# Loading the constants and making the masks inside the first stage of a transformer layer

## The diff under test

load_constants is gone. Stage A issues its first two input loads, then SyncE waits for GpSimd's fills and issues the loads in two lists: early (what stage A multiplies with or adds) and late (what later stages use, and fc1_b), then the swapped masks. GpSimd makes the masks in stage A's block. ScalarE and TensorE wait for the masks at their start, ScalarE for all early loads ahead of each hT eviction, TensorE ahead of the first weight matmul of each chunk, VectorE ahead of each split that adds a bias. fc1_b's transpose and its copy come last on TensorE and VectorE in stage A, in one of its PSUM banks, and SyncE's waits at the end of the stage take in the late loads and the swapped masks. The diff, with the removed body of load_constants cut (it stands above):

```diff
@@ -74,7 +74,7 @@
         queue.dma_start(v_in[:, slot, tiles], values[:, tiles]).then_inc(loaded[slot], 16)
 
 
-def stage_a(nc, x, scratch, const, keep):
+def stage_a(nc, x, w, scratch, const, keep):
 
     xn_dram, q_dram, k_dram, v_dram = scratch
     UNITS = 17
@@ -105,8 +105,12 @@
         cT = sb("cT", [P, CH])
         parts = sb("parts", [P, RING, PARTS, CH], F32R)
         vt = sb("vt", [P, 2, TPC, H * HD])
+        b1_rows = sb("b1_rows", [E * F // P, P])
         banks = ctx.enter_context(nc.psum_tensor("a_banks", [P, 8, CH], F32))
 
+        blank, made, swapped, b1_turned = sem("w_blank"), sem("w_made"), sem("masks_swapped"), sem("b1_turned")
+        early_in, late_in = sem("w_early_in"), sem("w_late_in")
+        early, late = constant_loads(w, const, b1_rows)
         x_in = [sem(f"x_in{i}") for i in range(2)]
         norm_step = sem("norm_step")
         var_ready = sem("var_ready")
@@ -132,6 +136,17 @@
         def _(sp):
             for n in range(2):
                 sp.dma_start(xs[:, n], x_chunks[n]).then_inc(x_in[n], 16)
+            sp.wait_ge(blank, 1)
+            with nc.allow_non_contiguous_dma(reason="short vectors, one value per partition"):
+                for dst, src in early:
+                    sp.dma_start(dst, src).then_inc(early_in, 16)
+                for dst, src in late:
+                    sp.dma_start(dst, src).then_inc(late_in, 16)
+            sp.wait_ge(made, 5)
+            for m in ("later_col", "later_row"):
+                for half in range(2):
+                    sp.dma_start(const[m + "_swapped"][half * HALF:(half + 1) * HALF, :],
+                                 const[m][(1 - half) * HALF:(2 - half) * HALF, :]).then_inc(swapped, 16)
             for c in range(NCH):
                 u, b, cc = c % 2, c // (NCH // B), c % (NCH // B)
                 sp.wait_ge(xn_ready, c + 1)
@@ -163,6 +178,33 @@
                 sp.wait_ge(v_stored[n], 16 * NCH)
             for n in range(RING):
                 sp.wait_ge(parts_stored[n], 16 * PARTS * (NQK // RING) * NCH)
+            sp.wait_ge(late_in, 16 * len(late))
+            sp.wait_ge(swapped, 16 * 4)
+
+        @block.gpsimd
+        def _(pool):
+            pool.memset(const["ident"][:, :], 0.0)
+            pool.memset(const["later_row"][:, :], 0.0)
+            pool.memset(const["later_col"][:, :], 0.0)
+            pool.memset(const["identb"][:, :], 0.0)
+            pool.memset(const["wu"][:, :, :], 0.0)
+            pool.memset(const["vb"][:, :], 0.0)
+            pool.memset(const["upper"][:, :], 1.0)
+            pool.memset(const["eps"][:, :], EPS)
+            pool.memset(const["ones"][:, :], 1.0).then_inc(blank, 1)
+            pool.wait_ge(blank, 1)
+            for m in ("ident", "identb"):
+                pool.affine_select(out=const[m][:, :], in_=const[m][:, :], compare_op=ALU.not_equal, fill=1.0, base=0,
+                                   pattern=[[-1, P]], channel_multiplier=1).then_inc(made, 1)
+
+            pool.affine_select(out=const["later_col"][:, :], in_=const["later_col"][:, :], compare_op=ALU.is_ge, fill=NEG, base=0,
+                               pattern=[[-1, P]], channel_multiplier=1).then_inc(made, 1)
+
+            pool.affine_select(out=const["later_row"][:, :], in_=const["later_row"][:, :], compare_op=ALU.is_ge, fill=NEG, base=0,
+                               pattern=[[1, P]], channel_multiplier=-1).then_inc(made, 1)
+
+            pool.affine_select(out=const["upper"][:, :], in_=const["upper"][:, :], compare_op=ALU.is_ge, fill=0.0, base=0,
+                               pattern=[[1, P]], channel_multiplier=-1).then_inc(made, 1)
 
         @block.vector
         def _(dve):
@@ -210,6 +252,7 @@
                 src = banks[:, QK[r] % 8, :]
                 dve.wait_ge(copied, unit(c, QK[r]))
                 if r < NQK // 2:
+                    dve.wait_ge(early_in, 16 * len(early))
                     dve.scalar_tensor_tensor(out=parts[:, slot, 1, :], in0=src,
                                              scalar=const[("qb", "kb")[r // 2]][:, r % 2:r % 2 + 1], in1=high,
                                              op0=ALU.add, op1=ALU.subtract).then_inc(lo_ready, 1)
@@ -232,6 +275,8 @@
                     chunk(i, u, True)
             chunk(NCH // 2 - 1, 0, True)
             chunk(NCH // 2 - 1, 1, False)
+            dve.wait_ge(b1_turned, 1)
+            dve.tensor_copy(const["b1T"][:, :], banks[:, (UNITS - 2) % 8, 0:P])
 
         @block.scalar
         def _(act):
@@ -253,6 +298,7 @@
                     elif k < 4:
                         out = hT[:, k - 2, :]
                         how = {"scale": const["ln1w"][:, k - 2:k - 1], "bias": const["ln1b"][:, k - 2:k - 1]}
+                        act.wait_ge(early_in, 16 * len(early))
                     elif k == C_UNIT:
                         out = cT[:, :]
                     elif k in QK:
@@ -271,6 +317,7 @@
                     act.wait_ge(unit_ready, c * UNITS + (k + 1 + 2 * UNITS))
                     act.activation(out, src, ACT.Identity, **how).then_inc(copied, 1)
 
+            act.wait_ge(made, 5)
             root(0, 0, 0)
             root(0, 0, 1)
             with act.Fori(0, NCH // 2 - 1) as i:
@@ -281,6 +328,7 @@
 
         @block.tensor
         def _(pe):
+            pe.wait_ge(made, 5)
             with pe.Fori(0, NCH // 2) as i:
                 for u in range(2):
                     c = i * 2 + u
@@ -295,6 +343,7 @@
                         if k in (0, 2):
                             pe.wait_ge((xn_ready, hn_ready)[k // 2], c + 1)
                         if k == C_UNIT:
+                            pe.wait_ge(early_in, 16 * len(early))
                             pe.wait_ge(copied, unit(c, 3))
                         if k == QK[NQK // 2]:
                             pe.wait_ge(copied, unit(c, C_UNIT))
@@ -329,6 +378,9 @@
                                         last = pe.matmul(out, hT[:, h, tokens], const["vw"][:, h, :],
                                                          start=h == 0, stop=h == KD - 1)
                         last.then_inc(unit_ready, 1)
+            pe.wait_ge(late_in, 16 * len(late))
+            pe.wait_ge(copied, unit(NCH - 1, UNITS - 1))
+            pe.transpose(banks[:, (UNITS - 2) % 8, 0:P], b1_rows[:, :], const["ident"][:, :]).then_inc(b1_turned, 1)
 
 
 PAIRS = GH // 2
@@ -1444,86 +1496,22 @@
             expert(E // 2 - 1, 1, False)
 
 
-def load_constants(nc, w, const, b1_rows):
...
+def constant_loads(w, const, b1_rows):
+
+    halves = "(h p) n -> p h n"
+    early = [(const["wd"][:, :, 0:DC], w["W_dq"].rearrange(halves, p=P)),
+             (const["wd"][:, :, DC:2 * DC], w["W_dkv"].rearrange(halves, p=P))]
+    early += [(const[name][:, :], w[key].rearrange("(h p) -> p h", p=P))
+              for name, key in (("ln1w", "ln1_w"), ("ln1b", "ln1_b"), ("qb", "q_b"), ("kb", "k_b"))]
+    early += [(const[name][:, :, :], w[key].rearrange(halves, p=P)) for name, key in (("qw", "q_w"), ("kw", "k_w"), ("vw", "v_w"))]
+    early += [(const["wu"][0:DC, 0, :], w["W_uq"]), (const["wu"][DC:2 * DC, 1, :], w["W_uk"]), (const["wu"][DC:2 * DC, 2, :], w["W_uv"])]
+    late = [(b1_rows[:, :], w["fc1_b"].rearrange("e (f p) -> (e f) p", p=P))]
+    late += [(const[name][:, :, :], w[key].rearrange(halves, p=P)) for name, key in (("ow", "o_w"), ("Wo", "W_o"), ("rw", "router_w"))]
+    for name, key in (("ln2w", "ln2_w"), ("ln2b", "ln2_b"), ("ob", "o_b")):
+        late.append((const[name][:, :], w[key].rearrange("(a d) -> a d", a=1).to_broadcast([P, D])))
+    v_bias = w["v_b"].rearrange("(g h d) -> h d g", h=GH, d=HD)
+    late += [(const["vb"][h * VW:h * VW + HD, :], v_bias[h]) for h in range(GH)]
+    return early, late
 
 
 def layer(nc, x, w, out):
@@ -1542,8 +1530,6 @@
         const = {n: ctx.enter_context(nc.sbuf_tensor(f"c_{n}", s, F32)) for n, s in shapes.items()}
         for n in ("identb", "later_col", "later_col_swapped", "later_row", "later_row_swapped"):
             const[n] = ctx.enter_context(nc.sbuf_tensor(f"c_{n}", [P, P], BF16))
-        with nc.sbuf_tensor("b1_rows", [E * F // P, P], F32) as b1_rows:
-            load_constants(nc, w, const, b1_rows)
         last = (ctx.enter_context(nc.sbuf_tensor("pv_last", [P, S], F32)), ctx.enter_context(nc.sbuf_tensor("rden", [P, S], F32)),
                 ctx.enter_context(nc.sbuf_tensor("sums", [P, GH * S // P], F32)), ctx.enter_context(nc.sbuf_tensor("rec", [P, GH * S // P], F32)))
         with ExitStack() as early:
@@ -1551,7 +1537,7 @@
             ks = early.enter_context(nc.sbuf_tensor("ks", [P, SLOTS, PAIRS, S], F32R))
             v_in = early.enter_context(nc.sbuf_tensor("v_in", [P, SLOTS, S // P, GH * HD], F32))
             loaded = [early.enter_context(nc.semaphore(f"loaded{i}")) for i in range(SLOTS)]
-            stage_a(nc, x, (xn_dram, q_dram, k_dram, v_dram), const, (qs, ks, v_in, loaded))
+            stage_a(nc, x, w, (xn_dram, q_dram, k_dram, v_dram), const, (qs, ks, v_in, loaded))
```

## The computation

```python
xn = layernorm(x)                                  # no weights
# attention 1
c_q, c_kv = xn @ W_dq, xn @ W_dkv                  # 256 -> 64
Q, K, V = c_q @ W_uq, c_kv @ W_uk, c_kv @ W_uv     # 64 -> 16 heads x 16
out1 = causal_attention(Q, K, V) @ W_o
# attention 2 and experts, on xn
h = layernorm(xn) * ln1_w + ln1_b
q, k, v = h @ q_w + q_b, h @ k_w + k_b, h @ v_w + v_b
hidden = xn + causal_attention(q, k, v) @ o_w + o_b
xt = layernorm(hidden) * ln2_w + ln2_b
out2 = hidden + experts(xt, xt @ router_w, fc1_w, fc1_b, fc2_w, fc2_b)
return x + out1 + out2
```

## Where the time went without the edit

| what | value |
|---|---|
| time, median of 3 | 2394.55 us (2393.84 to 2403.82) |
| the profiled execution, its span | 2398.3 us |
| TensorE matmul busy | 2246.4 us (94%) |
| VectorE busy | 1878.7 us (78%) |
| ScalarE busy | 1511.6 us (63%) |
| GpSimd busy | 496.1 us (21%) |

### One profiled run, no edit

How to read it: one execution, slowest core, us unless ns; L and a number is a source line. 1 busy time by engine, 2 the same in 40 slices (tenths; PEclk the granted TensorE clock), 3 DMA queues, 4 the chain that set the end, 5 groups by cost and what they waited for, 6 DMA issues and landing times. The chain is left out here.

```text
span 2398.3 us, 47343 instructions
## 1 busy us (share of the span) xinstructions
PE 2246.4 (94%) x18025; PEld 1343.6 (56%) x18025; DVE 1878.7 (78%) x3723; ACT 1511.6 (63%) x3190; POOL 496.1 (21%) x405
## 2 busy tenths in 40 slices
PE   4995999999999999999999999999996787999997
PEld 2553545544545454455445454454444676999997
DVE  3552998998998989989999899899824796666664
ACT  2541387787787877877878778778772212545443
POOL 0001000120201201202001001011004304777765
PEclk9997699999999999999999999999987798999999
DMA  5997325254253352541533525515015454444541
GB/s 154 292 270 225 36 28 64 30 68 57 31 74 46 47 64 34 68 56 29 73 46 46 64 34 68 60 24 74 11 20 162 147 167 115 109 110 120 126 117 32
DMA packets 145221, 203.78 MB, mean 85 GB/s; under 512 B 61227, under 2 KB 108033, under 8 KB 136705
## 3 DMA queue, kind: packets, MB, share of 16 engines
q1 hardware_dynamic: 132736, 191.11, 40.6%
q0 software_dynamic: 12288, 10.05, 3.1%
HBM read 134.24 MB, written 71.83 MB: 86 GB/s over the span
## 5 line engine op out<-in xcount | busy, mean ns | idle before, releaser
L686 DVE TENSOR_REDUCE rowmax<-m_banks 128x1 f32<-128x512 f32 (+3 forms) x2560 | 1377.3, 602 | 135.3 <-PE m_banks L613 83.1
L654 ACT ACTIVATE probs<-s_banks 128x512 f32<-128x512 f32 (+3 forms) x2560 | 1182.3, 540 | 325.9 <-PE s_banks L601 162.7
L601 PE MATMUL s_banks<-qs,ks 50*128 50x512 f32 (+3 forms) x2560 | 852.7, 432 | 8.7 <-ACT probs L654 5.8
L613 PE MATMUL m_banks<-ks,qs 48*128 48x512 f32 (+3 forms) x2560 | 830.1, 432 | 28.9 <-PEq L88 21.7
L601 PEld LDWEIGHTS s_banks<-qs,ks 50*128 50x128 f32 x2560 | 409.7, 186 | 388.4 <-ACT probs L654 373.3
L634 PE MATMUL v_bank<-probs,vs 128*32 128x512 f32 (+3 forms) x5120 | 608.1, 547 | 0.3
L613 PEld LDWEIGHTS m_banks<-ks,qs 48*128 48x128 f32 x2560 | 422.4, 189 | 235.8 <-DVE rowmax L686 183.4
L547 POOL CAST nparts<-negmax 128x16 fp32r<-128x16 f32 x64 | 12.6, 196 | 1176.3 <-DVE negmax L692 1176.3
L1433 PE MATMUL e_banks<-w_parts,hid_parts 128*128 128x256 f32 x1536 | 192.3, 287 | 1.6 <-DVE hid_parts L1352 1.4
L573 PE MATMUL m_banks<-c_identb,c_later_row 64*128 64x64 bf16 x1024 | 192.6, 197 | 0.0
L573 PE MATMUL m_banks<-c_identb,c_later_row_swapped 64*128 64x64 bf16 x1024 | 192.3, 197 | 0.0
(11 more groups left out here) (186 smaller groups left out, 1871.4 us busy)
## 6 DMA issues: line engine op xcount, KB each, us to landing
w<-in_L_ffn_fc_w SPq DMA_DIRECT2D x32, 1024.0 KB
qs<-q_scratch SPq DMA_DIRECT2D x96, 256.0 KB, 8.3
ks<-k_scratch SPq DMA_DIRECT2D x96, 256.0 KB, 10.1
q_scratch<-parts SPq DMA_DIRECT2D x64, 256.0 KB, 4.3
k_scratch<-parts SPq DMA_DIRECT2D x64, 256.0 KB, 4.5
v_scratch<-vt SPq DMA_DIRECT2D x16, 512.0 KB, 7.7
v_in<-v_scratch SPq DMA_DIRECT2D x32, 256.0 KB, 11.1
qs<-mrows SPq DMA_DIRECT2D x512, 2.0 KB
```

The costliest lines, as they stand in the source:

```text
L601: ins = pe.matmul(bank, ks[rows, slot, h // 2, k * P:(k + 1) * P], qs[rows, slot, h // 2, q * CH + first:(q + 1) * CH], start=True, stop=n ...
L613: ins = pe.matmul(bank[:, 0:width], qs[rows, slot, h // 2, t * P:(t + 1) * P], ks[rows, slot, h // 2, c * CH:c * CH + width], start=True, ...
L654: act.activation(probs[:, n % PR, 0:width], s_banks[:, (NS * group + n) % SRING, 0:width], ACT.Exp, scale=SCALE).then_inc(p_ready, 1)
L686: dve.tensor_reduce(out, scores, AX.X, ALU.max).then_inc(m_used, 1)
```

## A guess before measuring

The prediction took the kernel as serial behind the first input issue, with nothing overlapping ahead of it. Terms: -17.7 + 0.2 + 0.2 = -17.3 us, from 2394.55 to 2377.3 us (-0.72%), range 2373 to 2383 us.

## On the chip

Faster: a run takes 0.56% less time than it did.

| what | before | after |
|---|---|---|
| time, median of 20 executions each | 2394.02 us (2386.89 to 2405.16) | 2383.89 us (2369.86 to 2398.53) |
| ratio | | 0.9944, 95% interval 0.9928 to 0.9961 |
| span of the profiled execution | 2398.3 us | 2385.4 us |

Faster by 0.56% by the ratio, or 13.4 us (9.3 to 17.2), 10.1 us between the two medians; forecast were 17.3 us. The median stands 0.9 us above the top of the stated range, the ratio applied to the earlier median of 2394.55 us gives 2381.1 us, inside it.

What follows compares the result with a forecast made beforehand.

Steps and rivals of the forecast that it cites:

- The shift of the issue: Entry of the first stage: the first input loads are issued at about 0.80 us instead of 18.54, removing 17.7 us.
- The early constants arrive just in time for hT: First stage: 12 early constants are there by about 13.4 us, hT needs them 13.6 us after the input issue; 0.2 us charged.
- Late loads and swaps hold SyncE until about 17 us without harm: First stage: chunk 0's store and chunk 2's load are delayed, but both precede the first q_scratch store; no charge.
- fc1_b's transpose and copy at the stage's end: End of the first stage: the moved work adds no more than about 0.5 us, perhaps hidden behind last stores; 0.2 us charged.
- All later work follows, so the shift reaches the end: Whole kernel after the input issue: work follows in sequence, so the 17.7 us shift should reach the end.
- The strongest way to end slower: TensorE clock near 240 to 300 us stays low one more 60 us slice: +30 us, 2407 us; slower by over 0.5%: 0.03.

## Afterwards

### Why the prediction was right in direction and too large by about 4 us

The kernel became faster by 13.4 us by the ratio of 0.9944 (0.9928 to 0.9961; the medians are 2394.02 and 2383.89 us), where 17.3 us were forecast. The main cause is that the first input loads are issued at 0.80 us instead of 18.54 us. With those loads alone put back behind the constants, and the masks, the constants and all new waits kept inside the first stage, the kernel took 1.0017 (0.9986 to 1.0047) of the time before. Merging the blocks as such brought no gain that could be seen.

- *The shift of the issue, 17.7 us:* right, 17.74 us.
- *The early constants arrive just in time for hT, ScalarE's first output that needs them, 0.2 us charged:* the bound held with room, and the charge was nothing. The last early load was issued at 8.25 us and landed some 3 us later, at about 11.3 us where 13.4 were forecast, and hT, at 14.97 us, waited for TensorE's transpose. Even when hT came at 13.85 us, in the variant with the mask wait on VectorE, it waited for that transpose. A bound scaled down from all 23 loads, landing included, was cautious for 12 of them.
- *What the sum missed: the table load of 1.28 us.* The kernel before ran it on ScalarE while the input was still on its way. The changed kernel gives ScalarE a second wait, for the masks, ahead of its first square root. The masks were made by 3.97 us, but the load started at 6.65 us, released by VectorE's variance (why it waits for that and not for the masks is not shown), and hT came 14.17 us behind the input issue instead of 12.80. With the mask wait put on VectorE, which ScalarE's square root follows anyway, the load was back at 0.80 us and hT at 13.85 and 13.58 us in two profiles. Counted from the first statistics, hT came 8.87 us later in the kernel before, 10.22 us in the changed one, and 8.87 and 8.86 us with the wait on VectorE: 1.35 us. The Trainium skill, in "ScalarE: Activation LUTs", section "What ACT_TABLE_LOAD costs", gives about 1283 ns for the load and 1380 ns for a drain beside it, for every switch to a different set of functions; the trace agrees on the load (1.28 us), and the square root started at 7.95 us, 1.30 us after the load's start, so none of the drain is seen here.
- *Late loads and swaps hold SyncE until about 17 us without harm:* right. The first store went out at 16.84 us, the first q store at 25.52 us, 16.4 us earlier like all else.
- *fc1_b's transpose and copy at the stage's end, 0.2 us charged:* they cost nothing. They were done at 196.3 us, the last store of the stage was issued at 202.70 us.
- *All later work follows, so the shift reaches the end:* right up to about 1760 us, near the end of attention; from there the step fails as a statement on the measured average. Work stood 16.4 us ahead through the first stage and 15.85 us at the start of attention, as the stage's last stores took 0.5 us; at 1700 us three profiles of the changed kernel stood 15.8 to 17.2 us ahead. Behind about 1760 us executions of one kernel part by their granted clock: two of the unedited kernel before started their attention values within 0.3 us (279.4 and 279.1 us) and the last of them 9.7 us apart (1814.5 and 1804.8 us), with the clock at 0.59 in one and at 1.00 in the other from 1780 to 1800 us. At like mean clock the change is worth 16.5 us (0.963 or more: 2390.4 against 2373.9 us) and 15.7 us (below: 2402.7 against 2387.0 us). Over all those executions it is 12.9 us (means 2394.8 and 2381.9 us), since high clock came in 27 of 42 executions before and in 13 of 33 after: a share lower by 0.25, times some 12.7 us between the two groups, is the 3.2 us that are missing.
- *The strongest way to end slower, one more low stretch of clock:* the low clock did last longer in the profiled execution after the change, 0.50 through 40 us at the end of attention where it was 0.59 and 0.84 before. But it took back some 3 us in that pair (15.85 us ahead at the start of attention, 12.9 at the end), not 30 us, and it struck at the end of attention and behind it, not at the stage's start around 240 us. Nor is it in every execution of the changed kernel: a third one ran the same stretch at 1.00.

So of the 4 us too many, about 1.35 are the table load (shown by moving the wait), and about 3 are the unequal shares of high clock; the 0.5 us lost in the stage's last stores and the 0.4 us charged for nothing nearly cancel. Whether the change makes high clock rarer or chance dealt it so (p = 0.04 to 0.06, by the executions counted) stays open.

### What to carry to other kernels

An idle head of a serial program can be worth nearly its whole length (here 15.7 to 16.5 of 17.7 us at like clock) when the first load of the critical chain can be issued ahead of everything else; read the gain from where that issue moves to, not from the blocks that vanish. A wait added at the head of an engine can hold more than the work that needs it: look for a one-time setup instruction, here the table load, that used to run ahead of the wait, and put the wait on an engine that the chain passes through anyway. A change of half a per cent needs executions compared at like granted clock, or a marker in the trace ahead of the stretch where the clock scatters.

### What the hardware showed that was not expected

Two executions of the same kernel part by 9.7 us in the last 50 us of attention alone, with TensorE's granted clock at 0.59 in one and at 1.00 in the other from 1780 to 1800 us; through attention up to 1760 us they had stayed within half a microsecond. The groups of executions with a mean granted clock of 0.963 or more and below differ by 12.3 us before and 13.1 us after the change, and most of that lies in this stretch: in eight profiles the value matmuls of attention took 1523.7 to 1525.7 us at the higher mean clock and 1534.8 to 1540.4 us at the lower.
